# Loads on two queues, a split setup, a four-quarter gate spread and new step lists in a four-layer gated transformer kernel

## The chip, the cores and the metric

The kernel runs on one core of one Trainium2 chip. Its five engines each execute their own instruction stream: PE (TensorE, matrix products; PEld is its weight load), DVE (VectorE), ACT (ScalarE), POOL (GpSimd) and SP (SyncE, which here only issues transfers). They wait for one another through semaphores. The metric is the device time of one execution in microseconds (us), the median of several runs.

## The reference

Four images of 512 tokens with 128 features pass through four layers. Each layer adds a gated attention result and then a gated feed-forward result to x, each time from a layer norm of x:

```python
x = x + tanh(g_xattn[0]) * _L0_xattn_ref(_layernorm(x), ctx, ctx, mask, ...)   # 16 heads, 77 masked keys
x = x + tanh(g_ffn[0])   * _L0_ffn_ref(_layernorm(x), ...)      # top 2 of 8 experts, 128x128
x = x + tanh(g_xattn[1]) * _L1_xattn_ref(_layernorm(x), ctx, ctx, ...)   # 16 heads, 2x77 keys, softmax over the queries
x = x + tanh(g_ffn[1])   * _L1_ffn_ref(_layernorm(x), ...)      # top 1 of 8, gelu, 128->512->128, plus bias b2
x = x + tanh(g_xattn[2]) * _L2_xattn_ref(_layernorm(x), ctx, 32, ...)    # one head, the 32 largest of 77 scores
x = x + tanh(g_ffn[2])   * _L2_ffn_ref(_layernorm(x), ...)      # expert chosen by the position alone
x = x + tanh(g_xattn[3]) * _L3_xattn_ref(ctx, ctx, _layernorm(x), ...)   # 16 heads
x = x + tanh(g_ffn[3])   * _L3_ffn_ref(_layernorm(x), ...)      # top 2 of 8, silu-gated, 128->344->128
```

The second layer's feed-forward adds `b2` of the chosen expert times the gate: this is the "routed bias" below. The third layer's expert depends only on the token's position, so its gates are the same for the four images and are worked out once.

## The kernel before

x stays in on-chip memory (`w.x`, one 128x512 block for each image). The program has four parts in time. Stretch one does layer 0 and layer 1 up to the routing of the top-1 experts. Loop one runs the routed experts over tiles of 128 sorted rows. Stretch two does the rest of layers 2 and 3 up to the top-2 routing, and loop three runs those experts. Sorting goes through main memory: POOL scatters normed rows to `rows_1` or `rows_3` by computed positions, the loops gather tiles of them, and their outputs are scattered and gathered back.

In the two stretches every engine walks the same written list of steps (`ORDER_A` and `ORDER_C`, through `run`), and does its own share of each. A word such as `S20` is a letter, a piece and an image. In stretch one P makes the keys and values of the context and norms x, N is the setup, Q makes the queries, I the position gates of layer 2, S the scores (PE) and their shift by the maximum (DVE), A the attention sums, J the projection, G the gates, E the experts of layer 0, B their biases, U, V, X, Y and Z the attention of layer 1, L the routing logits, R the ranks, the scatter (piece 0) and the routed bias (pieces 1 and 2), K the keys of layer 2. In stretch two D takes the gathered outputs, H is the top-32 search, F spreads the position gates over the partitions, E are the position experts, T the routing gates. C is `keep_busy`: digit + 1 matmuls of 128x512 in bfloat16 into the free bank `td`, whose result nobody reads.

PSUM (PE's output memory) is split into the banks `pa` (four), `ta` (turned blocks, emptied by ACT), `td` (token rows, emptied by DVE) and `py` (attention sums). PE waits before it writes into a bank until the last reader is done; `ta` and `td` are one bank each, so each use waits for the use before.

The places that the change touches: `load_inputs` issues all inputs from SP in one sequence; `loaded_ctx` counts seven of them, `loaded_first` eight, `loaded` eight. `setup` (step N, DVE) scales weights and biases by the tanh of the gates, makes the masks (`maskb`, bfloat16) and `p0_bias`, and signals `setup_done` once. `pairs` (PE) and `take_pairs` (DVE) build the per-head values `V0` of one image. `spread2` (step F) makes four matmuls with eight gate rows each. `rows1` holds the routed bias.

Of the kernel before, what the change touches and what calls it, by code (L numbers as in the profile page):

```python
# [90 lines left out]
def words(text):  # L91
# [17 lines left out]
ORDER_C = words(  # L109
# [73 lines left out]
def allocate(nc, ctx):  # L183
# [38 lines left out]
    w.gate2T = sb("gate2T", [NE, T])  # L222
# [65 lines left out]
    w.loaded_x = [sem(f"loaded_x{k}") for k in range(NB)]  # L288
    w.loaded_first = sem("loaded_first")
# [151 lines left out]
class PE:  # L441
# [133 lines left out]
    def experts2(self, k, half):  # L575
# [3 lines left out]
        for t in (2 * half, 2 * half + 1):  # L579
# [5 lines left out]
            mm = pe.matmul(out, w.gate2T[:, tokens], w.be[:, 2, :], start=False, stop=True)  # L585
# [352 lines left out]
def a_tensor(nc, pe, w, s, q, sc):  # L938
    def keys0(k, piece):
        q.open_ta()  # L940
        if piece == 0:
            if k == 0:
                pe.wait_ge(w.loaded_ctx, 16 * N_CTX)
            pe.transpose(w.ta[:, 0:S], w.cx[:, k, :], w.ident[0:S, 0:S]).then_inc(s.ta_full, 1)
        else:
            pe.wait_ge(s.ta_out, filled(ORDER_A, FILLS_A, "P0", k))
# [4 lines left out]
    def queries0(k, piece):  # L951
        if piece == 0:
            if k == 0:
                pe.wait_ge(w.loaded_first, 16 * N_FIRST)
            q.pairs(k, w.v0[:, k, :], s, s.v_ready)
            q.turn_xn(s.xn0_ready, k)
        else:
            q.rows_by(sq(w, "q0"), k)

    def later(k, piece):  # L960
        if piece == 0:
# [4 lines left out]
            q.to_td(w.peT, w.sigs[:, :])  # L966
        else:
# [6 lines left out]
            pe.wait_ge(w.wg_scaled, 1)  # L974
# [3 lines left out]
    def scores0(k, t):  # L978
# [1217 lines left out]
```

## Time and profile before

| | us |
|---|---|
| three runs | 820.04, 821.21, 822.23 |
| median of the runs | 821.21 |
| the profiled execution, its own time | 823.01 |
| its span, first to last instruction | 821.10 |
| mean granted TensorE clock in it | 0.882 of full speed |

The profiled execution has 1.91 us around its span and lies 1.80 us above the median of the runs. Times of rows are read from the start of the span. The granted clock is 1.00 at 2.4 GHz and 0.50 at 1.2 GHz; a mean between the two tells what part of a stretch ran at either.

### The profile page before, as it was taken

Reading aid. Unit: us, or ns where it says so; the run is one execution under the profiler, and the core shown is the slowest. Engines: PE = TensorE matmul, PEld = TensorE weight load, DVE = VectorE, ACT = ScalarE, POOL = GpSimd, SP = SyncE. Lnnn points to the kernel's source line nnn. Section 1 sums busy time; section 2 is a strip of 40 time slices with the busy share of each in tenths; the row PEclk is TensorE's granted clock in tenths of the full one; section 3 lists DMA queues with packets and bytes.
Section 4 is the critical chain, followed back from the end, with each engine's and each line's share of the span. In section 5 each row is a group of like instructions: output and inputs, shape, how many; then the busy total and the mean of one; then the engine's idle time right before and its main releaser. Section 6 shows DMA issues by size and latency. Waiting matters only on the chain.

```text
span 821.1 us, 12307 instructions
## 1 busy us (share of the span) xinstructions
PE 655.9 (80%) x3712; PEld 435.2 (53%) x3712; DVE 578.1 (70%) x1805; ACT 291.8 (36%) x672; POOL 215.1 (26%) x224
## 2 busy tenths in 40 slices
PE   3898978799869989759799558889998983399991
PEld 2564443453433433326589334666775562399991
DVE  4839687957798787886555459489868676377763
ACT  3151312344424356422276344124141341134430
POOL 4121000311031130022334720022202327234441
PEclk9999989999979999965599755999999985599996
DMA  8999997000000000000122200000005001111126
GB/s 279 281 212 181 191 208 115 0 1 1 0 2 0 26 14 0 1 0 14 39 60 58 74 0 1 1 1 1 1 1 214 24 15 48 46 52 52 55 59 166
DMA packets 68008, 51.24 MB, mean 62 GB/s; under 512 B 4976, under 2 KB 65324, under 8 KB 67705
## 3 DMA queue, kind: packets, MB, share of 16 engines
q1 hardware_dynamic: 61753, 42.09, 24.3%
q0 software_dynamic: 3520, 7.27, 2.6%
q10 hardware_dynamic: 2688, 1.32, 0.6%
q8 instruction: 23, 0.38, 0.2%
q14 instruction: 24, 0.20, 0.1%
HBM read 21.05 MB, written 29.61 MB: 62 GB/s over the span
## 4 chain that ended last, share of the span: by engine, by line
PE 48%; DVE 32%; issue 6%; ACT 4%; DMA 4%; POOL 3%; DVEq 3%; SPq 1%; ACTq 0%; POOLq 0%
PE pa L1045 6%; PE pa L1946 5%; PE pa L534 5%; DVE x L702 5%; PE py L549 5%; PE pa L517 4%; PE td L584 4%; PE td L492 3%; DVE shifted L742 3%; DVE g L740 3%; PE py L1959 3%; DVE bn_st L638 3%; DVEq L1817 2%; PE py L1056 2%; POOL rows L916 2%
## 5 line engine op out<-in xcount | busy, mean ns | idle before, releaser
L901 POOL TENSOR_TENSOR rstd_x<-var,mhalf 128x4 f32<-128x4 f32 x32 | 33.3, 1040 | 287.4 <-DVE var L645 287.3
L1782 POOL DMA_INDIRECT outputs<-qT,dest x62 | 62.6, 1010 | 98.2 <-DVE dest L1872 83.9
L1946 PE MATMUL pa<-xnT,shifted 128*128 128x128 f32 x652 | 83.9, 285 | 1.5 <-ACT xnT L1906 1.5
L858 ACT ACTIVATE xn_rows<-x,shift_x,rstd_x 128x128 f32<-128x128 f32 x128 | 52.5, 483 | 84.1 <-POOL shift_x L903 84.1
L1045 PE MATMUL pa<-qT,K 128*128 128x512 f32 (+1 forms) x160 | 76.1, 614 | 7.0 <-ACT prob L1178 4.4
L1946 PEld LDWEIGHTS pa<-xnT,shifted 128*128 128x128 f32 x652 | 80.4, 202 | 2.3 <-DVE shifted L1827 2.3
L1178 ACT ACTIVATE prob<-pa,nmax 128x512 f32<-128x512 f32 (+1 forms) x80 | 54.3, 685 | 46.0 <-DVE nmax L1388 45.5
L740 DVE TENSOR_REDUCE g<-pa 128x8 f32<-128x616 f32 x64 | 50.8, 794 | 23.3 <-PE pa L517 22.5
L875 ACT ACTIVATE prob<-pa 128x512 f32<-128x512 f32 (+1 forms) x96 | 49.4, 607 | 34.0 <-PE pa L534 34.0
L1388 DVE TENSOR_REDUCE nmax<-pa 128x1 f32<-128x512 f32 (+1 forms) x80 | 52.4, 686 | 10.3 <-PE pa L1045 9.7
L1959 PE MATMUL py<-shifted,prob 128*128 128x128 f32 x404 | 54.5, 279 | 2.8 <-DVE prob L1861 2.2
L702 DVE SCALAR_TENSOR_TENSOR x<-pa,gate,x 128x128 f32<-128x128 f32 x128 | 44.9, 350 | 12.8 <-PE pa L571 8.7
L1045 PEld LDWEIGHTS pa<-qT,K 128*128 128x128 f32 (+1 forms) x160 | 28.5, 189 | 47.1 <-issue 25.4
L847 ACT ACTIVATE xnT<-ta 128x512 f32<-128x512 f32 x40 | 23.8, 596 | 82.4 <-PE ta L479 55.5
L742 DVE TENSOR_TENSOR shifted<-pa,g 128x616 f32<-128x616 f32 x64 | 51.2, 799 | 2.2
L1959 PEld LDWEIGHTS py<-shifted,prob 128*128 128x128 f32 x404 | 49.0, 192 | 5.7 <-issue 5.4
L479 PE MATMUL ta<-ident,xn_rows 128*128 128x128 f32 x144 | 27.9, 327 | 28.3 <-ACT xn_rows L858 20.4
L1827 DVE COPY shifted<-big 128x688 f32 (+1 forms) x64 | 31.7, 495 | 26.3 <-ACT prob L1914 9.6
L534 PE MATMUL pa<-ident,shifted 128*128 128x128 f32 (+1 forms) x384 | 47.4, 280 | 1.8 <-DVE shifted L742 1.5
L534 PEld LDWEIGHTS pa<-ident,shifted 128*128 128x128 f32 (+1 forms) x384 | 42.7, 133 | 9.7 <-ACT prob L875 4.2
L916 POOL DMA_INDIRECT rows<-xn_rows,pos x32 | 31.4, 982 | 55.1 <-DVE pos L784 29.6
L517 PE MATMUL pa<-K,xnT 128*128 128x308 f32 x128 | 39.7, 446 | 7.2 <-DVE shifted L742 5.8
(236 smaller groups left out, 1234.9 us busy)
## 6 DMA issues: line engine op xcount, KB each, us to landing
rows<-no_row SPq DMA_DIRECT2D x2, 10400.0 KB, 95.2
big<-in_big SPq DMA_DIRECT2D x1, 4288.0 KB, 12.7
big<-in_big SPq DMA_DIRECT2D x1, 4112.0 KB, 13.9
qT<-rows SPq DMA_DIRECT2D x60, 65.0 KB, 1.9
prob<-outputs SPq DMA_DIRECT2D x8, 256.0 KB, 4.4
x<-in_x SPq DMA_DIRECT2D x4, 256.0 KB, 6.6
W<-in_W SPq DMA_DIRECT2D x2, 512.0 KB, 3.5
prob<-outputs ACTq DMA_DIRECT2D x4, 256.0 KB, 6.5
```

The source lines that it names most:

```text
L517: mm = pe.matmul(bank, qT[:, t * P:(t + 1) * P], w.K0[:, k % 2, g * PAIRS1:(g + 1) * PAIRS1], start=not masked, stop=True)
L534: mm = pe.transpose(w.pa[0:n, g, t * P:(t + 1) * P], s0[:, t, g * PAIRS1 + a:g * PAIRS1 + a + n], w.ident[:, :])
L702: ins = dve.scalar_tensor_tensor(w.x[:, k, t, :], w.pa[:, u % 4, j * P:(j + 1) * P], gate[:, t, e:e + 1], w.x[:, k, t, :], ALU.mult, ALU.add)
L740: c.link(dve.tensor_reduce(mx, sc, AX.X, ALU.max))
L742: dve.tensor_tensor(out, sc, bcast(mx.rearrange("p (g h) -> p g h", g=2), 3, S), ALU.subtract).then_inc(s.score_used, 1)
L858: ins = act.activation(w.xn[:, k, t, :], w.x[:, k, t, :], ACT.Identity, scale=w.rstd_x[:, place, t:t + 1], bias=w.shift_x[:, place, t:t + 1])
L1045: pe.matmul(w.pa[0:n, g, :], w.K1[:, k % 2, g].rearrange("p c h j -> p (c h j)")[:, c:c + n], w.qT[:, k], start=True, stop=True).then_inc( ...
L1178: act.activation(w.prob[0:n, u % 8, :], w.pa[0:n, g, :], ACT.Exp, bias=w.nmax[0:n, u % 8:u % 8 + 1], accum_out=w.esum[0:n, u % 8:u % 8 + 1 ...
L1388: dve.tensor_reduce(w.nmax[0:n, u % 8:u % 8 + 1], w.pa[0:n, g, :], AX.X, ALU.max, negate=True).then_inc(s.max_ready, 1)
L1782: pool.indirect_dma_start(w.outputs[:, :], bass.IndirectOffsetOnAxis(ap=w.dest[:, place, j:j + 1], axis=0), w.tile_y[:, place, j, :], None ...
L1946: mm = pe.matmul(w.pa[:, bank, i * P:(i + 1) * P], first[:, j, (half * nc + i) * P:(half * nc + i + 1) * P], w.tile_rowsT[:, j * P:(j + 1) ...
L1959: mm = pe.matmul(out, w.prob[:, j, i * P:(i + 1) * P], second[:, j, i * P:(i + 1) * P], start=(i == 0), stop=(i == nc - 1))
```

## The change

The loads are issued from two queues in another order: ACT issues the identity, the context and three small ones before its first step, and SP issues image 0 of x, the first weights, the mask, image 1, the setup's inputs, images 2 and 3 and the rest. Five groups are counted in place of three. Setup is in two pieces: N0 makes only `identb` and `maskb`, which the scores need; N1 does the rest. `pairs` and `take_pairs` of an image move from its step Q0 to the end of its step S3, and POOL's addition of `p0_bias` to S3 too. The position gates are copied to four groups of 32 partitions (I2), and step F then takes each of its four matmuls from another group. The routed biases of images 2 and 3 (R1 and R2 of stretch one) become steps V0 and V1 at the head of stretch two. The lists are new, and the C steps with them: before, stretch one has 16 such matmuls and stretch two 9; now they have 52 and 25.

```diff
-    "P00 P01 P02 P10 P03 P11 P12 Q00 N0 I00 Q10 S00 S10 S20 I10 S30 P13 Q01 Q11 Q02 Q03 A00 A10 A20 S01 A30 Q12 S11 "
+    "P00 P10 P01 N00 Q00 P11 Q10 P02 S00 P12 S10 N10 Q01 S20 P03 Q11 I00 P13 S30 A00 A10 Q02 A20 I10 S01 I20 A30 S11 "
...
-    "K2 L23 R02 R11 L33 R21 R03 R12 C00 R13 K3 R22 R23 ")
+    "C20 C20 Z33 L22 L03 K1 L32 L13 K2 R01 R11 L23 R02 L33 R21 R03 K3 ")
...
-    "D00 D01 D10 D02 F0 Q00 Q10 D11 D12 H00 H10 Q01 Q02 Q11 M00 D03 H01 M10 O00 D13 Q12 H11 H02 H12 O10 F1 G0 M01 "
+    "V02 V12 V03 V13 F0 D00 D10 Q00 Q10 D01 D02 D11 H00 D12 Q01 H10 Q02 Q11 M00 D03 H01 M10 Q12 O00 H02 H11 O10 H12 "
...
     def setup(k, piece):
+        if piece == 0:
+            dve.wait_ge(w.loaded_early, 16 * N_EARLY)
+            c.mark(dve.tensor_copy(w.identb[:, :], w.ident[:, :]))
+            dve.wait_ge(w.loaded_mask, 16 * N_MASK)
+            c.link(dve.tensor_scalar(w.maskb[:, :, :], w.mask[:, :, :], 0.0, MASKED, ALU.is_equal, ALU.mult))
+            dve.sem_inc(w.setup_done, 1)
+            return
...
+        if t == NT - 1:
+            if k == 0:
+                pe.wait_ge(w.loaded_first, 16 * N_FIRST)
+            q.pairs(k, w.v0[:, k, :], s, s.v_ready)
...
     def spread2(c):
+        q.claim(*range(NG))
         for g in range(NG):
-            e = 2 * g + c
-            q.claim(g)
-            mm = pe.matmul(w.pa[:, g, :], w.ident[0:NE, e:e + 1].to_broadcast([NE, P]), w.gate2T[:, :], start=True, stop=True)
+            own, e = slice(g * GW, (g + 1) * GW), 2 * g + c
+            mm = pe.matmul(w.pa[:, g, :], w.ident[own, g * GW + e:g * GW + e + 1].to_broadcast([GW, P]), w.gate2T[own, :],
+                           start=True, stop=True)
...
+    def biases1(k, piece):
+        if piece == 0:
+            q.turn_gates(k)
+        else:
+            q.open_td()
+            pe.wait_ge(s.ta_out, filled(ORDER_C, FILLS_C, "V0", k))
+            q.to_td(w.xnT[0:NE, k], w.be[:, 1, :])
...
+def load_early(act, io, w):
+    load(act, w.ident[:, :], io["ident"], w.loaded_early)
+    load(act, w.cx[:, :, :], io["ctx"].rearrange("b j d -> j b d"), w.loaded_early)
+    load(act, w.cols[:, :], io["cols"], w.loaded_ctx)
+    load(act, w.hm[:, :, :], io["hm"], w.loaded_ctx)
+    load(act, w.rows[:, 0:1, :], io["rows"][0:1].partition_broadcast(P), w.loaded_ctx)
...
+    load_x(0)
+    load(sp, w.sq[:, 0:n0, :], io["sq"][:, 0:n0, :], w.loaded_ctx)
+    group(w.loaded_mask, N_MASK, [(w.mask, io["mask"].rearrange("(t p) j -> p t j", p=P)), (w.row_no[:, :], io["row_no"])])
+    load_x(1)
+    group(w.loaded_first, N_FIRST, [
+        (w.small8[:, :, :], io["small8"].partition_broadcast(P)), (w.sel2[:, :, :], io["sel2"]), (w.pm1[:, :, :], io["pm1"]),
+        (w.rows[:, 1:, :], io["rows"][1:].partition_broadcast(P)), (w.sq[:, n0:, :], io["sq"][:, n0:, :]), (w.peT, io["peT"]), (w.sigs[:, :], io["sigs"]), (w.wg[:, :], io["wg"])])
+    for k in range(2, NB):
+        load_x(k)
```

Three places show what moves. The first is DVE at the start, from the setup to the first shift of image 0 (`g` takes the maxima of the scores in `pa`, `shifted` the difference). Before:

```order
L757 TENSOR_TENSOR V<-pa,pm 52x4x32
L1299 CAST identb<-ident 128x128
L1301 TENSOR_SCALAR sq<-sq,small 128x128 x3
L1303 TENSOR_SCALAR rows<-rows,small 128x128 x5
L1304 COPY run<-small 128x8
L1305 TENSOR_SCALAR tile_base<-small 1x8
L1306 TENSOR_SCALAR maskb<-shifted 128x308
L1307 TENSOR_SCALAR shifted<-shifted 128x308
L1309 TENSOR_REDUCE g<-shifted 128x4
L1310 RECIPROCAL g<-g 128x4
L1311 TENSOR_SCALAR g<-g 128x4
L1312 TENSOR_TENSOR p_bias<-rows,g 128x512
```

Now, from the short setup piece on:

```order
L1319 CAST identb<-ident 128x128
L1321 TENSOR_SCALAR maskb<-shifted 128x308
L1313 TENSOR_TENSOR v<-td,rows 77x128
L640 BN_STATS bn_st<-x 128x6 x4
L643 BN_AGGR bn_mv<-bn_st 128x2 x4
L646 TENSOR_SCALAR mean_x<-bn_mv 128x4
L647 TENSOR_SCALAR var<-bn_mv 128x4
L742 TENSOR_REDUCE g<-pa 128x8
L744 TENSOR_TENSOR shifted<-pa,g 128x616
```

The long part of the setup now stands behind the second score step, the position gates behind the third, and the statistics of image 2 of x (L640 to L647) ahead of the first shift.

The second place is PE at the end of stretch one, from the ranks of image 3 (`hot,before`) to the first turned rows of loop one (`ta<-ident,qT`). Before:

```order
L612 MATMUL td<-hot,before 128x32
L613 MATMUL td<-hot,ones 128x32
L503 MATMUL ta<-ident,gate 8x128 x4
L605 MATMUL td<-identb 128x512
L503 MATMUL ta<-ident,gate 8x128 x4
L1110 MATMUL ta<-cT,sq 128x77
L1112 MATMUL td<-sq,cT 77x128
L595 MATMUL pa<-cx,sel 128x128 x2
L595 MATMUL pa<-cx,sel 52x128
L492 MATMUL td<-be,qT 128x128 x8
L1938 MATMUL ta<-ident,qT 128x128 x4
```

Now:

```order
L614 MATMUL td<-hot,before 128x32
L615 MATMUL td<-hot,ones 128x32
L1124 MATMUL ta<-cT,sq 128x77
L1126 MATMUL td<-sq,cT 77x128
L597 MATMUL pa<-cx,sel 128x128 x2
L597 MATMUL pa<-cx,sel 52x128
L1973 MATMUL ta<-ident,qT 128x128 x4
```

The turned gates and the products with `be` of images 2 and 3 are gone from here; they now open stretch two.

The third place is PE some forty rows earlier, around the last image's layer-1 attention (`py<-prob,vs` ends it). Before:

```order
L1056 MATMUL py<-prob,vs 32x512 x4
L492 MATMUL td<-sq,xnT 128x128 x4
L1075 MATMUL ta<-ident,xnT 128x128 x4
L479 MATMUL ta<-ident,xn_rows 128x128 x4
L503 MATMUL ta<-ident,gate 8x128 x4
L479 MATMUL ta<-ident,xn_rows 128x128 x4
L492 MATMUL td<-sq,xnT 128x128 x4
L485 MATMUL ta<-xnT,w_red 16x512
```

Now:

```order
L1070 MATMUL py<-prob,vs 32x512 x8
L505 MATMUL ta<-ident,gate 8x128 x4
L481 MATMUL ta<-ident,xn_rows 128x128 x4
L1089 MATMUL ta<-ident,xnT 128x128 x4
L494 MATMUL td<-sq,xnT 128x128 x4
L607 MATMUL td<-identb 128x512 x9
L481 MATMUL ta<-ident,xn_rows 128x128 x4
L487 MATMUL ta<-xnT,w_red 16x512
```

Nine keep-busy matmuls (`td<-identb`) now stand behind the last projection of image 2, and further groups of five and six come before the ranks.

## Rows read from the trace of the kernel before

**Rows 1.** The page's chain that ended last, share of the span by engine.
```profile
PE 48%; DVE 32%; issue 6%; ACT 4%; DMA 4%; POOL 3%; DVEq 3%; SPq 1%; ACTq 0%; POOLq 0%
```

**Rows 2.** Busy time of each engine by stretch, with granted clock and DMA.
```profile
core 0: us, PE busy (x) PEld busy (x) DVE busy (x) ACT busy (x) POOL busy (x), PEclk, DMA share, GB/s
0.00:30.00 30.00, 14.40 (x44) 9.00 (x45) 15.89 (x76) 9.16 (x24) 11.88 (x21) 1.00 0.91 307
60.00:345.00 285.00, 243.42 (x1134) 119.49 (x1132) 228.34 (x606) 109.51 (x271) 45.09 (x40) 0.96 0.34 55
345.00:402.00 57.00, 40.66 (x171) 26.88 (x163) 42.33 (x193) 13.46 (x31) 18.22 (x21) 0.61 0.04 15
460.00:520.00 60.00, 38.02 (x112) 20.68 (x111) 40.25 (x218) 21.63 (x40) 15.20 (x16) 0.55 0.07 19
672.00:709.00 37.00, 8.75 (x40) 7.44 (x40) 22.41 (x100) 4.48 (x12) 24.57 (x26) 0.54 0.16 51
```

**Rows 3.** Timeline at the start: start, us, engine, line, operation [idle before <-releaser].
```profile
9.31 0.43 SPq L1986 DMA_DIRECT2D small<-in_small  x1
9.88 0.87 DVE L638 BATCH_NORM_STATS2 bn_st<-x 128x6 f32<-128x128 f32 x4 [9.76 <-DMA x<-in_x]
11.53 1.04 POOL L901 TENSOR_TENSOR rstd_x<-var,mhalf 128x4 f32<-128x4 f32 x1 [1.87 <-DVE var L645]
```

**Rows 4.** Busy time by stretch again, for what the loads move early on.
```profile
2.00:14.00 12.00, 2.69 (x8) 1.49 (x8) 3.93 (x26) 2.15 (x7) 2.56 (x5) 1.00 0.89 247
14.00:16.00 2.00, 1.30 (x5) 0.94 (x6) 1.72 (x14) 1.20 (x5) 1.55 (x5) 1.00 1.04 403
```

**Rows 5.** DMA issues: what, engine, count, KB each.
```profile
rows<-in_rows SPq DMA_DIRECT2D x1, 768.0 KB
sq<-in_sq SPq DMA_DIRECT2D x1, 768.0 KB
```

**Rows 6.** Timeline from setup to the first shift of image 1.
```profile
22.63 0.67 DVE L1301 TENSOR_SCALAR sq<-sq,small 128x128 f32<-128x128 f32 x3
...
26.67 1.27 DVE L1325 TENSOR_TENSOR wg_norm<-wg 8x16 f32<-8x16 f32 x1 [0.15 <-DVE p_bias L1312]
...
29.98 0.80 DVE L740 TENSOR_REDUCE g<-pa 128x8 f32<-128x616 f32 x1
...
49.91 3.69 PE L534 MATMUL pa<-ident,shifted 128*128 128x128 f32 x32 [0.27 <-DVE V L757]
...
60.62 0.80 DVE L740 TENSOR_REDUCE g<-pa 128x8 f32<-128x616 f32 x1 [10.85 <-PE pa L517]
```

**Rows 7.** Timeline between stretch one and loop one.
```profile
401.98 28.03 SPq L1745 DMA_DIRECT2D qT<-rows  x14
...
404.55 0.69 DVE L728 TENSOR_TENSOR x<-td,x 128x512 f32<-128x512 f32 x1 [2.23 <-PE td L492]
...
405.34 1.08 PE L1938 MATMUL ta<-ident,qT 128*128 128x128 f32 x4 [0.90 <-DVE x L728]
```

**Rows 8.** The chain that ended last, in order of time: start, us, what.
```profile
314.50 1.62 PE td L605 x7
...
335.89 1.10 PE td L492 x8
...
360.20 2.05 PE td L492 x8
...
382.73 1.82 PE td L605 x4
...
421.68 2.17 DMA qT<-rows
```

**Rows 9.** Timeline of the attention sums, the outputs' arrival and the second spread.
```profile
53.53 1.06 PE L549 MATMUL py<-prob,V 128*32 128x512 f32 x8
...
464.36 0.84 DVE L818 TENSOR_TENSOR x<-x,prob 128x512 f32<-128x512 f32 x1 [6.74 <-DMA prob<-outputs]
...
501.24 7.19 PE L1512 MATMUL pa<-gate2T,ident 8*128 8x512 f32 x8
```

More of the change, by code:

```diff
@@ L584, in experts2 @@
                     pe.matmul(out, w.scaled[:, c, g, tokens], w.W0[:, e * P:(e + 1) * P], start=(c == 0 and g == 0), stop=False)
-            mm = pe.matmul(out, w.gate2T[:, tokens], w.be[:, 2, :], start=False, stop=True)
+            mm = pe.matmul(out, w.gate2T[0:NE, tokens], w.be[:, 2, :], start=False, stop=True)
         mm.then_inc(s.td_full, 1)
@@ L966, in later @@
             q.to_td(w.peT, w.sigs[:, :])
+        elif piece == 2:
+            q.open_ta()
+            for g in range(NG):
+                mm = pe.matmul(w.ta[g * GW:(g + 1) * GW, :], w.ident[0:NE, 0:GW], w.gate2T[0:NE, :], start=True, stop=True)
+            mm.then_inc(s.ta_full, 1)
         else:
@@ L1131, in norm, with setup @@
         a.norm_x(k, ready, filled(ORDER_A, NORMS_A, step, k), filled(ORDER_A, NORMS_XA, step, k))
-    def setup(k):
+    def setup(k, piece):
+        if piece == 0:
+            return
         act.wait_ge(w.loaded_first, 16 * N_FIRST)
@@ L1149, in later @@
             act.activation(w.sigs[:, :], w.sigs[:, :], ACT.Sign).then_inc(w.signed, 1)
+        elif piece == 1:
+            a.empty_ta(w.gate2T[0:NE, :], rows=NE)
         else:
-            a.empty_ta(w.gate2T[:, :], rows=NE)
+            a.empty_ta(w.gate2T[:, :])
     def gates0(k, piece):
@@ L1230, in spread0, with bias0 @@
         g.spread(w.K0[:, k % 2], w.k0T[:, k, :], 0).then_inc(s.keys_ready, 1)
-    def queries0(k, piece):
-        if piece:
-            return
-        pool.wait_ge(w.setup_done, 1)
+    def bias0(k):
+        pool.wait_ge(w.setup_done, 2)
         pool.wait_ge(s.xn0_ready, k + 1)
@@ L1275, in rows1 @@
             g.scatter(k, w.rows_1, w.cleared1)
-    run(ORDER_A, {"P": keys0, "Q": queries0, "I": later, "S": scores0, "J": at(0, lambda k: g.rstd_x(k, s.xn1_ready)),
+    run(ORDER_A, {"P": keys0, "I": later, "S": scores0, "J": at(0, lambda k: g.rstd_x(k, s.xn1_ready)),
                   "B": at(1, lambda k: g.rstd_x(k, s.xn2_ready)), "U": keys1, "V": bias1, "Y": at(1, lambda k: g.rstd_own(0)), "Z": project1, "R": rows1})
@@ L1293, in keys0, with setup @@
         dve.sem_inc(s.v_ready, 1)
-    def setup(k):
+    def setup(k, piece):
+        if piece == 0:
[4 more added lines that the diff above has]
+            dve.sem_inc(w.setup_done, 1)
+            return
         dve.wait_ge(w.loaded_first, 16 * N_FIRST)
         dve.wait_ge(w.gates_tanh, 1)
-        c.mark(dve.tensor_copy(w.identb[:, :], w.ident[:, :]))
         for name, gate in (("p0", 0), ("o2", 2), ("o3", 3)):
@@ L1313, in setup, with scores0 @@
         dve.sem_inc(w.setup_done, 1)
-    def queries0(k, piece):
-        if piece == 0:
+    def scores0(k, t):
+        d.shift(k, t)
+        if t == NT - 1:
             d.take_pairs(k, s)
     def later(k, piece):
+        if piece == 2:
+            return
         if piece:
@@ L1461, in keys2 @@
         d.take_pairs(k, sc)
-    run(ORDER_A, {"K": keys2, "P": keys0, "N": setup, "Q": queries0, "I": later, "S": d.shift, "A": d.weigh, "J": at(0, project0), "G": gates0,
+    run(ORDER_A, {"K": keys2, "P": keys0, "N": setup, "I": later, "S": scores0, "A": d.weigh, "J": at(0, project0), "G": gates0,
                   "E": lambda k, t: d.mix(k, w.gate[:, k], t), "B": at(1, biases0), "U": keys1, "X": attend1, "Y": turn1, "Z": project1,
@@ L1546, in rows3 @@
         q.ranks(w.both[:, :, :])
[L1548 removed]
+    def biases1(k, piece):
+        if piece == 0:
+            q.turn_gates(k)
+        else:
+            q.open_td()
+            pe.wait_ge(s.ta_out, filled(ORDER_C, FILLS_C, "V0", k))
+            q.to_td(w.xnT[0:NE, k], w.be[:, 1, :])
+    run(ORDER_C, {"V": biases1, "Q": queries2, "H": at(0, scores2), "M": attend2, "O": at(0, project2), "G": lambda k: q.turn_xn(s.xn1_ready, k),
                   "F": spread2, "E": experts2, "W": lambda k: q.turn_xn(s.xn2_ready, k), "S": scores3, "A": q.attend,
@@ L1597, in norm @@
         return at(1, lambda k: a.norm_x(k, ready, *[filled(ORDER_C, NORMS_C, step, k)] * 2))
-    run(ORDER_C, {"D": norm("D0", s.xn0_ready),
+    run(ORDER_C, {"V": at(0, lambda k: a.empty_ta(w.xnT[0:NE, k], rows=NE)), "D": norm("D0", s.xn0_ready),
                   "O": norm("O0", s.xn1_ready), "B": norm("B0", s.xn2_ready), "J": norm("J0", s.xn3_ready), "Q": queries2, "H": scores2, "M": attend2,
@@ L1998, in load_inputs @@
     n0 = SQ.index("v0") + 1
-    group(w.loaded_ctx, N_CTX, [
-        (w.cx[:, :, :], io["ctx"].rearrange("b j d -> j b d")), (w.ident[:, :], io["ident"]), (w.sq[:, 0:n0, :], io["sq"][:, 0:n0, :]),
-        (w.cols[:, :], io["cols"]), (w.rows[:, :, :], io["rows"].partition_broadcast(P)), (w.hm[:, :, :], io["hm"]),
-        (w.row_no[:, :], io["row_no"])])
-    for k in range(NB):
+    load_x(0)
[6 more added lines that the diff above has]
+    for k in range(2, NB):
         load_x(k)
-    group(w.loaded_first, N_FIRST, [
-        (w.sel2[:, :, :], io["sel2"]), (w.pm1[:, :, :], io["pm1"]), (w.small8[:, :, :], io["small8"].partition_broadcast(P)),
-        (w.mask, io["mask"].rearrange("(t p) j -> p t j", p=P)), (w.sq[:, n0:, :], io["sq"][:, n0:, :]), (w.peT, io["peT"]),
-        (w.sigs[:, :], io["sigs"]), (w.wg[:, :], io["wg"])])
     group(w.loaded, N_REST, [
```

56 lines of the change are left out of this document (30 added, 26 removed), and 20 rows, old and new, of tables (ORDER_A, ORDER_C).

## Prediction

> **What bounds the kernel now.** I read the chain that ended last first. PE holds 48% of it and DVE 32% [rows 1], and the reader should see that they alternate: neither is the bound for long, so time is gained where one of them stands without the other having work. The view by stretch shows where that is [rows 2]. In the first 30 us PE is busy 14.40 us and DVE 15.89 us while the loads run at 307 GB/s: this part waits for data. From 60 to 345 us both are busy over 80% (243.42 and 228.34 us of 285): this part is packed, and 41.6 us of PE and 56.7 us of DVE are idle in pieces. From 345 to 402 us the mean granted clock is 0.61, so PE ran at the lower level for about 78% of 57 us. From 672 to 709 us POOL is the busiest (24.57 us of 37), with its scatters. The timeline then shows three places at which the change aims: DVE begins at 9.88 us and only then sees x [rows 3], the first shift comes at 29.98 us [rows 6], and loop one starts 3.4 us after its first tile was asked for [rows 7].
>
> **Loads and setup in two pieces.** Before, the first shift stands behind the whole setup and the position gates on DVE [rows 6]. Now DVE does statistics of images 0 and 1, the short piece, and statistics of image 2, then the first shift. So the last thing to land ahead of it is image 2 of x. Ahead of it and with it go 3404 KB: three images of 256 KB (512x128 f32), `rows` and `sq` with 768 KB each [rows 5], the first three weights with 192, `sel2` with 371, context and mask with 154 each, and smaller ones of 229 together; by their shapes all of these have the sizes of before. Before, 247 GB/s times 12 us, 2.96 MB, had moved by 14 us, and 403 GB/s flowed then [rows 4]. 3.49 MB are through at 14 + 0.53/0.403 = 15.3 us. The statistics take 1.65 us (9.88 to 11.53 us, [rows 3]), so the first shift comes at about 17.2 us with its wake-up. PE's way to the first scores starts at about 5 us, when image 0 has landed, and takes some ten, so it is done by then. That is 12.8 us earlier.
>
> This lead isn't kept whole, since the work that went ahead of the shift before now stands behind it. Until the attention of image 0 starts DVE has: eight reduce-and-subtract pairs of 1.66 us (two operations of 0.80 us and their gaps, [rows 6]), 13.3 us; the long setup piece, 22.63 to 26.67 us less 0.3 us for the mask, 3.7 us; the position gates, 26.67 to 29.98 us, 3.3 us; the statistics of image 3, 1.6 us; the values of image 0 and two small adds, 1.3 us. That is 23.2 us, so the attention starts at 40.4 us where it started at 49.91 us: a lead of 9.5 us. Then Q02 and I10 stand between its matmuls (1.1 us of PE), and the pairs of images 1 to 3, which were done before it, come later (0.7 us of DVE each, one of them in the stretch to 86 us in which DVE has no gap). I take **7 us**. The bounds: 4.5 us if image 2 or the `loaded` group comes 2.5 us later than the bytes say, 9.5 us if the inserted steps lie in idle time.
>
> By the Trainium skill, "DMA: Bandwidth & Descriptors", section "Issuing engines are not separate DMA queues", a second issuing engine saves only the time that its sequencer takes to issue. By that, the two queues would be worth five issues of 0.43 us, 2.2 us, and the sum below would be smaller by 4.8 us. The sum above goes by bytes over one path, and its gain is the order, not the second queue.
>
> **The routed biases.** Loop one's tiles are asked for at 401.98 us and a tile lands about 2.2 us later [rows 7, 8], at 404.2 us; PE turns it at 405.34 us, because it stands behind the last bias (DVE's add at 404.55 us). With the biases gone this is **1.2 us** earlier. Upper bound 3 us, since DVE then also starts staging the experts' weights at about 400 us and not at 405.2 us; lower bound 0 if the scatters of image 3 come later in the new list. At the head of stretch two the biases cost two chains of turned gates, copy, product and add. DVE waits there 6.74 us for the outputs, until 464.36 us [rows 9], and PE has nothing but F0. Two chains of at most 4.3 us (at the lower clock) started at 457 us end at 465.6 us, so without that cover they would cost 1.2 us; at the higher clock they end by 463 us. I take 0.
>
> **Clock and keep-busy steps, 345 to 402 us.** Eight projection matmuls take 1.10 us at 335.89 us and 2.05 us at 360.20 us [rows 8]: the lower level doubles PE's part of the chain. Of 40.66 us of PE work some 31.7 us ran at that level, and 15.9 us would be the most to win. The list has 20 keep-busy matmuls here where it had 5. A keep-busy matmul costs 0.23 us at the higher clock (1.62 us for seven) and 0.46 us at the lower (1.82 us for four, [rows 8]); 15 more cost 6.9 us if all lie on the path at the lower clock. Between 15.9 us won and 6.9 us lost I take a gain of **3 us**, under the middle of 4.5, because the four of before at 382.73 us left the mean at 0.61.
>
> **The rest of the two lists.** Between 60 and 345 us the steps stand in much the same succession. 21 more keep-busy matmuls cost 4.8 us if all lie on the path at 0.23 us, and the mean clock of 0.96 leaves them little to win. A better interleaving can win from the idle 41.6 us of PE. I take 0, with 5 us to either side. In stretch two the second spread takes 7.19 us for its eight passes [rows 9]. Eight passes into four different groups of 32 output partitions take 1.06 us at the higher clock, so about 2.1 us at the lower; four groups of input rows are like these, not the same. This saves up to 5 us of PE, but DVE is in the top-32 search until 512 us and starts scaling after it. In the new list that scaling stands one step earlier. I take **1.5 us**, with bounds 0 and 5. At the end of stretch two POOL's scatters set the pace [rows 2] and PE is idle for 28 us, so 12 keep-busy matmuls there change nothing: 0.
>
> **Sum.** 7 + 1.2 + 3 + 0 + 1.5 = 12.7 us. The span goes from 821.1 to 808.4 us and the profiled execution from 823.0 to 810.3 us. It lay 1.8 us above the median of the runs, so the median goes from 821.2 to **808.5 us**.
>
> **Rivals.**
> - The clock holds. If the keep-busy steps keep PE at the higher level from 345 us to the end of stretch one, 8 us come instead of 3 and the packed part may give 4.5 more: 799 us. For it speaks that PE, idle for some 9 us between 347 and 358 us, gets nine matmuls exactly there; against it that the stretch is full of short matmuls with waits.
> - The lead is eaten. If the 21 keep-busy matmuls of the packed part lie on the path (4.8 us), the tail gains nothing, and 2.2 us of lead, 1.2 and 1.5 us remain: 816.3 us. For it speaks that both engines are over 80% busy there; against it that a lead in a packed part is a plain shift.
> - Only the issue is saved. Then the start gains 2.2 us instead of 7: 813.3 us. This is the rule of the page named above; against it stands that DVE's wait ends with data, and that the setup moves behind the shift.
> - Slower: keep-busy matmuls in front of waiting work. The 36 more of stretch one, all on the path at the lower clock, cost 16.4 us. Against 9.7 us won elsewhere that gives +6.7, 828 us. It decides from 21 of the 36 on. For it speaks that the clock is low where 15 of them stand; against it that PE has gaps there of more than their length.
>
> **How the numbers follow.** I give the forecast 0.50 (802 to 814 us), the held clock 0.20, the eaten lead 0.14, the issue alone 0.07 and the slower case 0.08. The range takes in the held clock and most of the eaten lead: 798 to 819 us. A difference of 0.3% (2.5 us) is about what a measurement of this kernel can tell. Faster than 818.7 us: the forecast, the held clock, the issue alone and 0.08 of the eaten lead, 0.85; within it 0.07; slower 0.08.
>
> **What the profile after would show.** The first shift at 16 to 19 us, behind statistics that wait for x; the attention of image 0 at 39 to 43 us and the first shift of image 1 near 53 us; loop one's turned rows released by their own transfer, not by DVE; the second spread at 2 to 3 us; the mean clock of the last 57 us of stretch one above 0.61. The prediction is wrong if the lead of some 7 us at image 1 isn't seen again at the start of loop one, or if keep-busy matmuls stand in the chain there with more than 3 us.

## The result and the profile after

The changed kernel takes 816.03 us (median of 5 runs, 812.04 to 816.71) against 821.21 us (median of 5, 820.04 to 825.79); the ratio is 0.9932, 95% interval 0.9909 to 0.9955. It is faster, by 5 us where 12.7 were forecast. The profiled execution took 816.71 us with a span of 814.9, 6.2 us under that of before.

Where the lead over the kernel before stood, by the timelines of the two profiles (us):

| event | before | after | lead |
|---|---|---|---|
| first shift of image 0 (DVE) | 29.98 | 20.64 | 9.34 |
| attention sums of image 0 (PE) | 49.91 | 44.06 | 5.85 |
| first shift of image 1 | 60.62 | 57.61 | 3.01 |
| first shift of image 2 | 79.80 | 80.25 | -0.45 |
| last addition to x in layer 1's attention | 368.30 | 364.12 | 4.18 |
| last scatter of stretch one begins (POOL) | 399.47 | 393.68 | 5.79 |
| first turned rows of loop one (PE) | 405.34 | 399.18 | 6.16 |
| first turned rows of loop three (PE) | 709.63 | 702.52 | 7.11 |
| end of the span | 821.1 | 814.9 | 6.2 |

The head wins 9.34 us and has lost all of it 60 us later. What is left at the end comes from other places: 4.6 us between 80 and 364 us, 2.0 from there to loop one, 0.95 in loop one and stretch two, less 0.9 at the end.

DVE in the changed kernel, first the wait for image 2 of x, then the first shift, the long setup piece, the position gates, the last of image 0's values, and the shifts of images 1 and 2:

```profile
17.88 0.87 DVE L640 BATCH_NORM_STATS2 bn_st<-x 128x6 f32<-128x128 f32 x4 [2.75 <-DMA x<-in_x]
...
20.64 0.80 DVE L742 TENSOR_REDUCE g<-pa 128x8 f32<-128x616 f32 x1 [1.20 <-PE pa L519]
...
27.24 0.67 DVE L1327 TENSOR_SCALAR sq<-sq,small 128x128 f32<-128x128 f32 x3
...
35.61 0.16 DVE L1353 TENSOR_TENSOR wg_norm<-wg 8x16 f32<-8x16 f32 x1
...
43.25 0.67 DVE L759 TENSOR_TENSOR V<-pa,pm 128x128 f32<-128x128 f32 x3
56.13 0.15 DVE L1350 COPY wgT<-td 16x8 f32<-16x8 f32 x1 [12.21 <-PE td L983]
57.61 0.80 DVE L742 TENSOR_REDUCE g<-pa 128x8 f32<-128x616 f32 x1 [1.33 <-PE pa L519]
...
61.71 3.36 DVE L753 RECIPROCAL xnT<-py 128x512 f32<-128x512 f32 x1 [0.93 <-PE py L551]
...
77.76 0.67 DVE L759 TENSOR_TENSOR V<-pa,pm 128x128 f32<-128x128 f32 x3
80.25 0.80 DVE L742 TENSOR_REDUCE g<-pa 128x8 f32<-128x616 f32 x1 [1.82 <-PE pa L519]
```

These answer to [rows 3] and [rows 6]. The first shift is released by the scores, not by the statistics. From it to the end of the values DVE works 23.3 us nearly without a gap, the 23.2 us of the prediction. Then it stands idle for 12.21 us while PE sums the attention of image 0. PE's rows of the same stretch show what the scores waited for and what stands between those sums:

```profile
8.99 0.68 PE L951 MATMUL ta<-cT,sq 128*128 128x77 f32 x2 [2.96 <-DMA rows<-in_rows]
...
14.79 2.08 PE L487 MATMUL ta<-xnT,sq 128*128 128x512 f32 x2
...
29.32 1.12 PE L487 MATMUL ta<-xnT,sq 128*128 128x512 f32 x2 [0.32 <-ACT cT L849]
...
36.11 0.71 PE L953 MATMUL td<-sq,cT 128*77 128x128 f32 x2 [3.34 <-DVE g L1357]
...
44.06 5.35 PE L536 MATMUL pa<-ident,shifted 128*128 128x128 f32 x32 [1.60 <-DVE V L759]
...
51.20 0.66 PE L481 MATMUL ta<-ident,xn_rows 128*128 128x128 f32 x4
...
55.39 0.60 PE L979 MATMUL ta<-ident,gate 128*8 128x128 f32 x4
...
58.73 1.06 PE L972 MATMUL ta<-gate2T,ident 8*32 8x512 f32 x8
...
76.45 1.04 PE L597 MATMUL pa<-v,sel 77*128 77x128 f32 x6 [0.28 <-DVE shifted L744]
77.42 0.66 PE L481 MATMUL ta<-ident,xn_rows 128*128 128x128 f32 x4
78.69 0.29 PE L518 MATMUL pa<-maskb,identb 128*128 128x308 bf16 x1 [0.61 <-POOL K L924]
```

The context's matmuls wait until 8.99 us for the last of their loads. At 36.11 us PE has stood 3.34 us behind the position gates on DVE, which have the bank `td`; the granted clock of 30 to 60 us is 0.83 (1.00 before), and the first attention sums take 5.35 us, 3.69 before [rows 6]. The last row names POOL's keys, but those are the keys of image 3. By the program the scores of image 2 wait there for the bank of `pa` from which DVE takes the values of image 1 until 78.4 us.

By stretch, as [rows 2]:

```profile
0.00:30.00 30.00, 18.00 (x64) 10.25 (x64) 14.81 (x57) 9.66 (x24) 9.04 (x17) 1.00 0.95 297
60.00:345.00 285.00, 252.10 (x1172) 126.08 (x1164) 225.79 (x618) 110.74 (x274) 48.88 (x43) 0.95 0.35 56
345.00:402.00 57.00, 34.34 (x166) 23.22 (x167) 42.18 (x196) 13.81 (x31) 18.40 (x21) 0.74 0.06 19
```

The 1.00 of the first stretch isn't what its matmuls show: the two at 14.79 us took 2.08 us, the same two at 29.32 us 1.12.

The end of stretch one now runs at 0.74 (0.61 before). Its chain of waits ends differently from [rows 7]: two groups of keep-busy matmuls (L607) with 3.53 us, later twelve scatters back to back, then the transfer, then the turn, and no bias.

```profile
362.49 2.13 PE td L607 x5
...
368.55 1.40 PE td L607 x6
...
379.56 1.04 POOL rows L918
...
392.41 0.96 POOL rows L918
...
393.68 2.27 DMA rows<-xn_rows,pos
396.12 0.38 ACTq L1780
...
396.96 2.08 DMA qT<-rows
399.18 1.10 PE ta L1973 x4
```

### The profile page after: what moved, and what is told of

It is laid out like the page before. It is cut to its first block, busy times and chain, and to the rows that moved or that the text cites. A ratio compares the mean times of both kernels' runs of the same rounds, so it can differ in the third digit from the quotient of the medians.

```text
span 814.9 us, 12433 instructions
## 1 busy us (share of the span) xinstructions
PE 656.1 (81%) x3772; PEld 437.7 (54%) x3772; DVE 574.0 (70%) x1805; ACT 292.6 (36%) x673; POOL 216.2 (27%) x224
## 4 chain that ended last, share of the span: by engine, by line
PE 46%; DVE 33%; issue 6%; POOL 4%; DMA 4%; ACT 3%; DVEq 2%; SPq 1%; ACTq 1%; POOLq 0%
PE pa L1981 6%; PE pa L1059 6%; PE pa L536 5%; PE pa L519 4%; DVE x L704 4%; PE py L551 4%; DVE shifted L744 3%; DVE g L742 3%; PE td L494 3%; PE py L1994 3%; POOL rows L918 3%; PE td L586 3%; DVE bn_st L640 2%; PE py L1070 2%; DVE K L1684 2%
## 5 line engine op out<-in xcount | busy, mean ns | idle before, releaser
L1059 PE MATMUL pa<-qT,K 128*128 128x512 f32 (+1 forms) x160 | 73.9, 601 | 3.9 <-ACT prob L1196 2.6
L536 PE MATMUL pa<-ident,shifted 128*128 128x128 f32 (+1 forms) x384 | 50.6, 291 | 2.7 <-DVE V L759 1.6
L849 ACT ACTIVATE xnT<-ta 128x512 f32<-128x512 f32 (+1 forms) x42 | 25.0, 595 | 71.5 <-PE ta L481 53.5
L536 PEld LDWEIGHTS pa<-ident,shifted 128*128 128x128 f32 (+1 forms) x384 | 45.1, 139 | 9.8 <-DVE shifted L744 3.7
L519 PE MATMUL pa<-K,qT 128*128 128x308 f32 x128 | 47.2, 460 | 0.0
```

The source lines that it names most:

```text
L519: mm = pe.matmul(bank, qT[:, t * P:(t + 1) * P], w.K0[:, k % 2, g * PAIRS1:(g + 1) * PAIRS1], start=not masked, stop=True)
L536: mm = pe.transpose(w.pa[0:n, g, t * P:(t + 1) * P], s0[:, t, g * PAIRS1 + a:g * PAIRS1 + a + n], w.ident[:, :])
L1059: pe.matmul(w.pa[0:n, g, :], w.K1[:, k % 2, g].rearrange("p c h j -> p (c h j)")[:, c:c + n], w.qT[:, k], start=True, stop=True).then_inc( ...
```

## The experiments

The theory: the head's lead is lost to late loads and to what stands in front of and between the attention sums of image 0, before the packed part begins; the gain comes from the lists behind it. The rivals: keep-busy matmuls ate the lead, or the packed part gives any lead back. Each kernel is the changed kernel with the edit named, timed in five or more runs beside the kernel before (819.5 to 820.0 us there).

| | edit | median us | ratio to before (95%) | first shift of image 1, of image 2 | loop one |
|---|---|---|---|---|---|
| | the changed kernel | 816.03 | 0.9932 (0.9909 to 0.9955) | 57.61, 80.25 | 399.18 |
| e1 | no keep-busy in stretch one | 813.46 | 0.9914 (0.9885 to 0.9942) | 58.24, 80.47 | 401.76 |
| e2 | old list from J00 on | 820.61 | 1.0009 (0.9987 to 1.0032) | 57.28, 80.11 | 406.41 |
| e3 | all loads from SP | 814.05 | 0.9916 (0.9885 to 0.9948) | 57.80, 80.43 | 396.69 |
| e4 | setup and gates behind the scores | 809.32 | 0.9865 (0.9834 to 0.9895) | 50.23, 72.86 | 392.13 |
| e5 | I1, I2 later | 816.73 | 0.9963 (0.9947 to 0.9979) | 55.62, 78.91 | 398.30 |
| e6 | routed biases back | 813.09 | 0.9926 (0.9898 to 0.9954) | 57.78, 80.01 | 399.24 |
| e7 | old list of stretch two | 814.31 | 0.9915 (0.9881 to 0.9948) | 56.90, 79.11 | 398.20 |
| e8 | spread from one group | 814.78 | 0.9952 (0.9929 to 0.9975) | 56.85, 79.08 | 394.40 |
| e9 | pairs before J0 | 812.58 | 0.9904 (0.9886 to 0.9923) | 57.80, 79.30 | 396.58 |
| e10 | e4, image 0's queries first | 810.98 | 0.9895 (0.9864 to 0.9926) | 52.59, 75.22 | 394.53 |
| e11 | e4 and e9 | 804.21 | 0.9787 (0.9755 to 0.9819) | 50.67, 72.17 | 389.09 |
| e12 | e10 and e9 | 808.75 | 0.9853 (0.9823 to 0.9882) | 52.82, 74.32 | 391.29 |

How far such numbers carry: e6, e7, e8 and the changed kernel have the same stretch one up to the last addition to x of layer 1's attention. It came at 364.00, 363.05, 359.26 and 364.12 us. A single profile tells nothing under 5 us there; up to image 2's first shift such kernels differ by 1.2 us, and from the last addition to loop one (e7, e8) by 0.1. The first shift lies between 20.06 and 20.97 us in the kernels that have the loads and the head of the changed kernel (e1, e2, e5 to e9 and itself), and their first attention sums take 5.35 us in six of them and 3.68 in e5 and e8.

**e4, the setup behind the scores.**

```diff
-"... S10 N10 Q01 S20 P03 Q11 I00 P13 S30 A00 ..."
+"... S10 Q01 S20 P03 Q11 P13 S30 N10 I00 A00 ..."
```

> The changed kernel with the long setup piece and the position gates moved behind the last score step of image 0, so that DVE does them while PE sums the attention of image 0 (DVE waits 12.2 us there). Theory (a lead that is there when the packed part begins is kept; the changed kernel had none left at 80 us): the attention of image 0 starts at 36 to 38 us (44.06), the first shift of image 1 comes at 49 to 52 us (57.61), loop one starts at 392 to 395 us and the time is 809 to 812 us. Rival (the packed part between 60 and 345 us gives any lead back): the head is as early, but loop one starts at 398 to 400 us and the time is 815 to 817 us.

DVE's timeline in e4, from the last of image 0's values to the first shift of image 1, and below it PE's first attention sums:

```profile
37.54 0.67 DVE L759 TENSOR_TENSOR V<-pa,pm 128x128 f32<-128x128 f32 x3
38.13 0.66 DVE L1327 TENSOR_SCALAR sq<-sq,small 128x128 f32<-128x128 f32 x3
...
48.74 0.15 DVE L1350 COPY wgT<-td 16x8 f32<-16x8 f32 x1 [2.02 <-PE td L983]
50.23 0.80 DVE L742 TENSOR_REDUCE g<-pa 128x8 f32<-128x616 f32 x1 [1.33 <-PE pa L519]
```

```profile
38.35 3.69 PE L536 MATMUL pa<-ident,shifted 128*128 128x128 f32 x32
```

The 12.21 us of idle time are 2.02, and the first shift of image 1 comes 7.4 us earlier. The sums run at 3.69 us again, but that is not the edit's doing: they take 5.35 us in e11, which has the same steps up to them, and 3.68 in e8, which has those of the changed kernel. Between kernels with equal sums the lead is 6.6 us (e4 and e8) and 6.9 us (e11 and the changed kernel). At image 2 it is 7.4 us, or 6.2 against e8; at loop one 7.05, or 2.3 against e8, where a single profile can't tell more. The times settle it: the ratio falls by 0.0067, 5.5 us, and with the same edit on top of e9 (e11) by 0.0117, 9.6 us; in both pairs the intervals don't meet. So the packed part keeps a lead. The rival that it gives any lead back is out.

**e1, no keep-busy matmuls in stretch one.** All `C` steps are gone from `ORDER_A`.

> The changed kernel without the 52 keep-busy matmuls of stretch one; the lists are otherwise the same. Theory (the lead of the start was lost to late loads and to the steps put between the attention sums of image 0): the keep-busy matmuls stand in idle time of PE and hold the clock up, so without them the first turned rows of loop one come at 399 to 402 us (399.18 with them) and the time is 816 to 819 us. Rival (keep-busy matmuls stand in front of waiting work and ate the lead): the image-1 pieces at 80 us come 1.5 us or more earlier, loop one starts at 395 us or earlier, and the time is 812 us or less.

The first shift of image 2 comes at 80.47 us, not earlier, and from that of image 1 it takes 22.23 us, as in e6 to e8 with the keep-busy matmuls (22.21 to 22.23): none of them ate the lead. From the last addition of x to loop one it takes 39.37 us, 35.06 with them, and the granted clock there says why:

```profile
345.00:402.00 57.00, 35.69 (x128) 24.78 (x129) 39.52 (x183) 11.34 (x27) 18.66 (x21) 0.54 0.06 19
```

So at the end of stretch one they earn 4.3 us, although two groups of them stand in the chain there. The whole time doesn't show it: 816 to 819 us were expected, and without them the kernel is no slower (0.9914 and 0.9932 overlap). This profile has 298.8 us from loop one to loop three where the changed one has 303.3, with the same list.

**e2, the old list behind the new head.** From J00 on `ORDER_A` is that of before (Q12 and Q03 ahead of it), with its keep-busy steps and the routed biases.

> The changed kernel with the list of stretch one as it was from step J00 on (routed biases of images 2 and 3 and the keep-busy steps at their old places); its new head, loads, setup and stretch two stay. Theory (the head's lead is gone by 80 us, and what the change wins comes from the list behind it and from the biases): loop one starts at 404 to 406 us and the time is 819 to 822 us, that of the kernel before. Rival (the head's lead is kept by a list that fits it and the new list ate it): loop one starts at 398 to 402 us and the time is 814 to 818 us.

Loop one starts at 406.41 us, 1.07 us later than in the kernel before, and the time is that of the kernel before. With the old list behind them the new loads, the split setup, the new head and the new stretch two are worth nothing; all that the change wins comes with the list from J00 on. Neither its keep-busy matmuls nor the moved biases carry that alone, since without either the ratio is as low (e1 with 0.9914, e6 with 0.9926). What is left, by exclusion, is the order of its steps.

**e3, one queue.** Image 0 of x, then ACT's five transfers, then the rest, all from SP.

```diff
+    load(sp, w.ident[:, :], io["ident"], w.loaded_early)
...
-            load_early(act, io, w)
```

> The changed kernel with all loads issued by SP: image 0 of x, then the five transfers that ACT issued, then the rest in the same order. Theory (the two queues share one path, and the five context transfers waited behind image 1 of x and the mask): the context group is complete before 7.5 us (8.9 with two queues), the first shift comes at 18 to 20 us (20.64), and the time is within 2 us of 816. Rival (a second queue saves issue time and nothing else): everything is 2.2 us later, the first shift at 22.8 us, the time 816 to 818 us.

```profile
8.37 0.68 PE L951 MATMUL ta<-cT,sq 128*128 128x77 f32 x2 [2.97 <-DMA sq<-in_sq]
```

With one queue PE goes on at 8.37 us, where the group was expected before 7.5 us, and the first shift comes at 20.02 us, both 0.6 earlier than in the changed kernel. That is no more than scatter: the kernels with two queues have 8.41 to 9.34 us and, with this order of steps, 20.06 to 20.97 us. So the second queue saves nothing that can be seen. The Trainium skill's page "DMA: Bandwidth & Descriptors", section "Issuing engines are not separate DMA queues", says that a second issuing engine saves only issue time. The run agrees as far as it goes: without the second queue neither the context nor the first shift comes later, and of the issue time nothing reaches the first shift here.

**e5 and e9, two steps between image 0 and image 2.** e5 puts I1 and I2 in the place of six keep-busy matmuls; e9 makes the pairs of images 1 to 3 ahead of the projection of the image before.

```diff
-"... A20 I10 S01 I20 A30 S11 Q12 C50 J00 ..."
+"... A20 S01 A30 S11 Q12 I10 I20 J00 ..."
```

> The changed kernel with the two later pieces of the position gates (I1 and I2) taken from between the attention sums of image 0 and put in the place of the six keep-busy matmuls behind step Q1 of image 2. Theory (steps between the attention sums push the pieces of image 1 back one for one, since DVE has nothing else to do): the reciprocal of image 0 starts at 59.5 to 60.2 us (61.71), the first shift of image 2 at 78.3 to 79.0 us (80.25), loop one starts at 397 to 398 us and the time is 814 to 815 us. Rival (PE is packed there, so that the place of 1.8 us of work does not matter): the first shift of image 2 stays at 80 to 80.5 us, and the time is 816 us.

The first shift of image 1 comes 2 us earlier and the reciprocal at 58.80 us, but 1.66 us of that are the first sums, which take 3.68 us here as in e8. Against e8 the first shift of image 1 comes 1.2 us earlier, that of image 2 only 0.2, and the time shows nothing. So the steps cost where they stood and again where they went. The expectation held for image 2's shift by the shorter sums, and missed in the time.

```diff
     def project0(k):
+        if k + 1 < NB:
+            q.pairs(k + 1, w.v0[:, k + 1, :], s, s.v_ready)
```

> The changed kernel with the per-head values (pairs) of images 1 to 3 made one step earlier, ahead of the projection J0 of the image before, where PE has keep-busy matmuls; those of image 0 stay behind its last score step. Theory (between two score steps the pairs hold a bank of pa that the next scores need, and that costs 2.1 us at image 1, not 0.7): the first shift of image 2 comes at 78.2 to 79.2 us (80.25), those of images 2 and 3 win likewise, loop one starts at 396 to 398 us and the time is 812 to 815 us. Rival (only the 0.7 us of DVE counts, and it is spent in either place): the first shift of image 2 at 79.6 to 80.4 us and the time 816 us.

In e9 DVE takes the values of image 1 ahead of the projection, and the wait of 1.82 us ahead of image 2's first shift is 0.28:

```profile
69.22 0.68 DVE L759 TENSOR_TENSOR V<-pa,pm 128x128 f32<-128x128 f32 x3 [0.15 <-PE pa L597]
...
79.30 0.80 DVE L742 TENSOR_REDUCE g<-pa 128x8 f32<-128x616 f32 x1 [0.28 <-PE pa L519]
```

From image 1's first shift to image 2's it takes 21.50 us, 22.64 in the changed kernel and 22.21 to 22.23 in e6 to e8, which have the same steps there. Made earlier, the pairs cost 0.7 to 1.1 us less at image 1; the theory had 2.1, the rival nothing. Alone, the ratio overlaps that of the changed kernel.

**e6, the routed biases back at the end of stretch one**, and V0 and V1 gone from stretch two.

> The changed kernel with the routed biases of images 2 and 3 back at the end of stretch one and gone from the head of stretch two. Theory (they stood on the path only at the end of stretch one): loop one starts at 400.4 to 402.5 us (399.18), the way from there to the start of loop three is as long as with them (303 us), and the time is 817 to 819 us. Rival (they cost at the head of stretch two what they cost before): loop one is later by as much, but stretch two is shorter by 1 to 3 us, and the time is 816 us.

PE's end of stretch one in e6:

```profile
395.79 2.07 PE L494 MATMUL td<-be,qT 8*128 8x128 f32 x8 [0.78 <-DVE x L730]
399.24 1.08 PE L1973 MATMUL ta<-ident,qT 128*128 128x128 f32 x4 [1.38 <-DMA qT<-rows]
```

The biases are done before the tile lands; without them PE stands 8.52 us there. Both expectations are wrong at loop one: it starts where it did. Stretch two is 3.0 us shorter, as the rival had it, but that isn't shown to be a price of theirs: e1, e4 and e10 are as short with the biases in it, and up to the first addition of the position experts' output (DVE, L722) e6 takes 115.55 us from loop one and the changed kernel 115.01.

**e7 and e8, stretch two.** e7 keeps the new bias steps and has the old list behind them; e8 takes each spread from one group of partitions.

> The changed kernel with the list of stretch two as it was (four keep-busy groups fewer), behind the four new bias steps at its head. Theory (the new list of stretch two and its keep-busy matmuls give nothing that can be measured): from the start of loop one to the start of loop three it takes 302 to 305 us (303.34 with the new list, 304.29 in the kernel before), and the time is 814 to 817.5 us. Rival (the new list wins there what the bias steps cost): that way takes 306 us or more, and the time is 818 us or more.

> The changed kernel with the four matmuls of each spread taken from the same group of 32 partitions again; the gates are still copied to four groups. Theory (PE's time in the spread lies behind the top-32 search of DVE): the second spread takes 4 to 7.5 us (1.14), but loop three starts within 1.5 us of 702.5 us and the time is 815 to 817.5 us. Rival (the spread stands on the path): loop three starts 3 to 5 us later and the time is 819 to 821 us.

From loop one to loop three e7 takes 303.42 us and e8 302.64 (303.34). For e7 that is the theory: the new list of stretch two moves nothing that can be measured. For e8 the likeness misleads. Its first spread takes 7.03 us, 2.33 in the changed kernel, both at a granted clock of 0.50. ACT has to empty the four banks behind it and norms image 0 only then. In e8, and below it in the changed kernel:

```profile
451.28 7.03 PE L1538 MATMUL pa<-gate2T,ident 32*128 32x512 f32 x8
458.43 1.88 ACT L1600 ACTIVATE big<-pa 128x2048 f32<-128x2048 f32 x1 [9.13 <-PE pa L1538]
460.20 1.64 ACT L860 ACTIVATE xn_rows<-x,shift_x,rstd_x 128x128 f32<-128x128 f32 x4
```

```profile
458.09 1.88 ACT L1600 ACTIVATE big<-pa 128x2048 f32<-128x2048 f32 x1 [4.03 <-PE pa L1538]
462.13 1.65 ACT L860 ACTIVATE xn_rows<-x,shift_x,rstd_x 128x128 f32<-128x128 f32 x4 [2.16 <-POOL shift_x L905]
```

Counted from loop one, this norm begins at 65.80 us in e8 and at 62.95 in the changed kernel, and the first addition of the position experts' output comes at 117.83 and 115.01: 2.8 us that stay. Behind that point the changed kernel's profile meets the lower clock and e8's doesn't (last section), which hides them at loop three. Against e1, e4 and e10, which have the new spread and a clock like e8's, e8 is 2.5 to 3.8 us longer there. So the spread does stand on the path, by its first use, as the rival had it; the time can't tell (0.9952 and 0.9932 overlap). The second spread takes 4.56 us in e8, across a rise of the clock, and 1.14 in the changed kernel (7.19 at the lower clock before [rows 9]), and adds nothing to the 2.8 us:

```profile
490.72 4.56 PE L1538 MATMUL pa<-gate2T,ident 32*128 32x512 f32 x8
```

```profile
492.59 1.14 PE L1538 MATMUL pa<-gate2T,ident 32*128 32x512 f32 x8
```

**e10, image 0's queries first**, on top of e4.

```diff
-"P00 P10 P01 N00 Q00 P11 Q10 P02 S00 P12 S10 Q01 ..."
+"P00 P01 P10 N00 Q00 Q10 S00 P11 S10 P02 P12 Q01 ..."
```

> The kernel with the setup behind the last score step of image 0 (e4), and ahead of that image 0 alone: its queries and first scores come before the keys and values of image 1 and the statistics of image 2. Theory (the first shift waited for PE's way to the first scores, with work of image 1 between): the first shift comes at 17.5 to 18.8 us (20.82 in e4), the attention of image 0 starts at 36 to 37 us (38.35), loop one at 389.5 to 391 us and the time is 0.15 to 0.3% under that of e4 (0.9865 of the kernel before). Rival (DVE has the same work until the attention, so an earlier first shift is no earlier end): the attention starts at 38 to 38.8 us, and the time is that of e4.

The first shift comes at 18.75 us, so it did wait for PE's way to the scores. The attention is 2.35 us later than in e4, which neither side expected:

```profile
30.67 0.28 PE L946 MATMUL ta<-ident,cx 77*128 77x77 f32 x1 [2.31 <-ACT xnT L849]
...
40.70 3.69 PE L536 MATMUL pa<-ident,shifted 128*128 128x128 f32 x32
```

With the statistics of image 2 behind the scores, its norm on ACT comes later, and ACT's later work, for which PE waits here, queues behind it. DVE then waits 2.30 and 2.15 us ahead of the last scores.

**e11 and e12, what the experiments point to.** e11 is e4 with e9; e12 is e10 with e9.

> The setup behind the last score step of image 0 (e4) and the pairs of images 1 to 3 ahead of the projection of the image before (e9). Theory (both gains are leads in packed work and add up): the first shift of image 1 at 50 us as in e4, that of image 2 about 1 us earlier than in e4 (72.86), loop one at 389 to 391 us (392.13), the time 0.983 to 0.986 of the kernel before. Rival (a change of 1 us is lost in what the clock does from run to run): first shift of image 2 as forecast, but the ratio 0.986 to 0.988.

> All three: setup behind the scores, queries of image 0 first, pairs ahead of the projections. Theory (they are leads of the same packed part): first shift at 17.5 to 18.8 us, attention of image 0 at 36 to 37 us, first shift of image 2 at 69 to 71 us, time 0.980 to 0.984 of the kernel before (803 to 806 us). Rival (DVE holds the attention where it is): 0.985 to 0.987.

e11 takes 804.21 us (798.94 to 806.88), 0.9787 of the kernel before: it beats both kernels. The two gains alone would multiply to 0.9837 (0.9865 times 0.9904 / 0.9932), so they add up and may do a little more; 0.983 to 0.986 were expected. e12 carries e10's loss with it and misses its forecast.

## Why the prediction was wrong

**The step that failed is the first term, "I take 7 us" for the loads and the setup in two pieces.** It measured a lead of 3.0 us at the first shift of image 1 and none at image 2; the lower bound, for bytes 2.5 us late as they were, was 4.5. Four parts of it missed:
- The first shift, forecast at 17.2 us behind image 2 of x, came at 20.64 behind PE. Image 2's statistics were done at 19.43 us, so the bytes were some 2.5 us late too, but PE's way to the scores was the longer one. It was put at "starts at about 5 us" and "some ten": it began at 5.64, stood 2.96 us for the rest of the context's loads until 8.99, had work of image 1 in between and ran at the durations of the lower clock. That is 3.4 us.
- The DVE sum of 23.2 us was right (23.3), and with it the attention at 44.06 us (20.64 + 23.4). But it counted the setup and the gates as work that must come first. e4 shows that they need not: behind the scores they fit into 12 us in which DVE is idle, and some 7 us are won at image 1. I had seen that idle time as [rows 6] show it (10.85 us) and not asked what could stand in it.
- Between the attention and image 1, Q02 and I10 cost 1.1 us as forecast. The 1.66 us of the slower first sums had no term. PE waited 3.34 us behind the moved gates, and the clock fell, but that the wait made the sums slow isn't shown: e8 waits 2.84 us there and has 3.68 us, e11 has no such wait and 5.35.
- From image 1 to image 2 another 3.46 us went: I20 ahead of the last sums (1.0), the pairs (0.7 to 1.1 by e9, where 0.7 was the estimate), and the rest to scores at the lower clock and small waits. I2 had no term at all.

**The routed biases** were put at 1.2 us at the end of stretch one and are worth nothing there (e6). That the turn stood behind the last bias was read rightly from before; but the same list brings the ranks forward, the scatters become the end, and the biases then fit into PE's wait of 8.5 us. At the head of stretch two they were put at 0, and e6 agrees. **Clock and keep-busy** were put at 3 us: e1 gives 4.3 us at this place, with the mean clock at 0.74 and 0.54, and nothing in the whole time. The prediction named keep-busy matmuls with more than 3 us in the chain there as a sign of being wrong; they stand in it with 3.53 us, and yet the way is longer without them. Both terms together, 4.2 us, stand against a lead that grew by 2.0 us from the last addition to loop one; the old list did the same way in 36.58 us (e2) and 37.04 (before), the new in 35.06.

**The rest of the list** was put at 0, with 5 to either side: from image 2's first shift to the last addition it wins 4.6 us in the profiles, at the edge of what they tell; e2 against the changed kernel says that the list from J00 on, its end included, makes the whole gain, some 0.8%. So the gain came from a term that was put at nothing. **The spread** was put at 1.5 us by its second use, with DVE's search as the cover that might hide it. The price of the passes was right (2.33 us for the first spread at the lower clock, where some 2.1 were named, and 1.14 for the second, which met the higher), and the cover did hide the second. What had no term is the first: with the old spread it holds up ACT's norm of image 0, behind the new bias steps, 2.8 us between e8 and the changed kernel. That 1.5 us lie near this is luck. What of it is won against the kernel before isn't shown; the first spread there took 4.47 us (at 457.08 us), across a fall of the clock from 1.00 to 0.50. **The tail of stretch two** was put at 0, and e7 agrees.

**The rivals.** The time is that of "the lead is eaten" (816.3 us), but not by its mechanism: keep-busy matmuls had no part in it (e1). "Only the issue is saved" fell with e3, and "slower" with e1. "The clock holds" did so in part (0.74) and its 799 us are far off. The chances as given add up to 0.99; the eaten lead enters them once with 0.14 and once with 0.15.

What stays open: why executions of the same list meet the lower clock at different places, which is 3 us between loop one and loop three, and how much of the 4.6 us behind image 2 is order and how much is the clock of a single execution.

## What to carry to other kernels

When a change brings the first work forward, list what each engine still has to do before the packed part, and put what isn't needed yet into the next idle stretch: a lead that reaches the packed part is kept, one that is spent ahead of it is gone. Cost a step at every place where it stands and by who waits for its result there, not only by its own duration. What ended a stretch before may not end it after: price a removed step against the next thing that would be late. Two profiles that meet different clocks can hide or make 3 us; compare them at a point ahead of where their clocks part.

## What the hardware showed beside that

The same instructions meet a clock that falls at different times. From loop one to loop three, with one list, e1, e4 and e10 took 298.8 to 300.2 us and the changed kernel, e3, e5, e9, e11 and e12 302.9 to 303.5. In 520 to 580 us the granted clock is 1.00 in the three short ones and 0.91 to 0.98 in the others. The first eight score matmuls of layer 3 take 4.47 us at 528.36 us in the changed kernel and 2.34 us at 519.58 us in e4. The two kernels there:

```profile
520.00:580.00 60.00, 53.99 (x319) 38.60 (x317) 49.48 (x142) 18.53 (x39) 12.96 (x13) 0.91 0.00 1
```

```profile
520.00:580.00 60.00, 55.30 (x354) 40.50 (x353) 54.37 (x138) 20.21 (x44) 13.91 (x14) 1.00 0.00 1
```

And with four groups of input partitions the eight passes of a spread take nearly what eight passes into four groups of output partitions take (1.06 us [rows 9]): 1.14 us at the higher clock and 2.33 at the lower, where one group took 7.03 (e8).
